# Two PSUM buffers each for the down product and the turned rows of the first expert loop

## The edit

The turned rows and the down product now use both banks 4 and 7. The down product of tile i goes to the first half of bank 7 (even i) or 4 (odd i), the turned rows of tile i to the second half of bank 4 (even) or 7 (odd). Each waits for the reader of two tiles back in place of one. Since a product and turned rows of another tile now lie in the same bank, four waits are added, so that no engine reads a bank while TensorE writes it: the down product of tile i waits for the copy of the turned rows of tile i+3; the reduction of tile i waits for the transposes of tile i+5 (TURN_AHEAD is 5); ScalarE's copy of the turned rows of tile i waits for the reduction of tile i-5; and at the loop's start the second turn comes behind a wait for the routing table in bank 7. What is computed, and the number and size of the instructions, stay the same.

```diff
--- before.py
+++ after.py
@@ -785,9 +785,10 @@
         PREFIX, TABLE, EXPERT = bank[2], bank[7], bank[0]
         EW = TILES * E0
         PE_AHEAD = 2
-        T_bank = bank[4].bitcast(F16)[:, 0:XW2]
+        TURN_AHEAD = DOWN_LAG + 3
+        T_banks = [bank[b].bitcast(F16)[:, 4 * D:4 * D + XW2] for b in (4, 7)]
         hidT_bank = [bank[5 + u][:, 0:H0] for u in range(2)]
-        y_bank = bank[7][:, 0:2 * D].rearrange("p (s d) -> p s d", s=2)
+        y_banks = [bank[b][:, 0:2 * D].rearrange("p (s d) -> p s d", s=2) for b in (7, 4)]
         MIX_BANK = (0, 1, 2, 3)
         REC_FROM, REC_EVERY = 14, 9
         LATE_FROM, LATE_EVERY = 2, 3
@@ -920,10 +921,10 @@
 
             def turn(i):
                 pe.wait_ge(sg(f"xg{i % XG}"), 16 * (i // XG + 1))
-                if i >= 1:
-                    pe.wait_ge(sg("xT"), i)
+                if i >= 2:
+                    pe.wait_ge(sg("xT"), i - 1)
                 for s in range(2):
-                    mm = pe.transpose(T_bank[:, s * D:(s + 1) * D], xg[:, i % XG, s * D:(s + 1) * D], ident16)
+                    mm = pe.transpose(T_banks[i % 2][:, s * D:(s + 1) * D], xg[:, i % XG, s * D:(s + 1) * D], ident16)
                 mm.then_inc(sg("xT_ps"), 1)
 
             def expert_of(i):
@@ -949,8 +950,10 @@
 
             def down(i, weights):
                 pe.wait_ge(sg("hid_low"), i + 1)
-                if i >= 1:
-                    pe.wait_ge(sg("y_sb"), i)
+                if i >= 2:
+                    pe.wait_ge(sg("y_sb"), i - 1)
+                pe.wait_ge(sg("xT"), min(i + TURN_AHEAD - 1, NT))
+                y_bank = y_banks[i % 2]
                 for c in range(C0):
                     hh, hl = (hidT[:, i % 2, s, c * P:(c + 1) * P] for s in range(2))
                     both = weights[:, :, 2 * H0 + c * P:2 * H0 + (c + 1) * P]
@@ -962,9 +965,10 @@
             pe.wait_ge(sg("w_low"), len(LOW_POOL))
             pe.wait_ge(sg("w_low_dve"), len(LOW_DVE) - len(LATE))
             at_of = {0: expert_of(0)}
-            for i in range(PE_AHEAD):
+            turn(0)
+            pe.wait_ge(sg("route_dve"), AFTER["dst_row"])
+            for i in range(1, PE_AHEAD):
                 turn(i)
-            pe.wait_ge(sg("route_dve"), AFTER["dst_row"])
             for i in range(NT + DOWN_LAG):
                 if i + PE_AHEAD < NT:
                     turn(i + PE_AHEAD)
@@ -1013,7 +1017,9 @@
                 act.wait_ge(sg("xT_ps"), i + 1)
                 if i >= 4:
                     act.wait_ge(sg("up_ps"), i - 3)
-                act.activation(xT[:, i % 4, :], T_bank, ACT.Copy).then_inc(sg("xT"), 1)
+                if i >= TURN_AHEAD:
+                    act.wait_ge(sg("y_sb"), i - TURN_AHEAD + 1)
+                act.activation(xT[:, i % 4, :], T_banks[i % 2], ACT.Copy).then_inc(sg("xT"), 1)
 
             def high(i):
                 act.wait_ge(sg("turned_ps0"), BATCH + i + 1)
@@ -1204,9 +1210,11 @@
 
             def keep(i):
                 dve.wait_ge(sg("y_ps"), i + 1)
+                if i + TURN_AHEAD < NT:
+                    dve.wait_ge(sg("xT_ps"), i + TURN_AHEAD + 1)
                 if i >= YR:
                     dve.wait_ge(sg(f"y_out{i % YR}"), 16 * (i // YR))
-                dve.tensor_reduce(y_sb[:, i % YR, :], y_bank.rearrange("p s d -> p d s"), AX, ALU.add
+                dve.tensor_reduce(y_sb[:, i % YR, :], y_banks[i % 2].rearrange("p s d -> p d s"), AX, ALU.add
                                   ).then_inc(sg("y_sb"), 1)
 
             for i in range(NT + 3):
```

## What the kernel has to compute

```python
def _L0_ffn_ref(x, Wr, br, Wgate, bgate, W1, W3, W2):
    B, T, D = x.shape                       # 16, 126, 128; experts E = 16, hidden H = 512
    xf = x.reshape(-1, D)
    tw = _routing_weights(xf, Wr, br, Wgate, bgate)
    out = jnp.zeros_like(xf)
    for e in range(E):
        h = jax.nn.silu(xf @ W1[e]) * (xf @ W3[e])
        out = out + tw[:, e:e + 1] * (h @ W2[e])
    return out.reshape(B, T, D)
...
h = h + _L0_ffn_ref(_layernorm(h, axis=-1), L0_ffn_Wr, L0_ffn_br, ...)
```

## Where the time went without the edit

| | us |
|---|---|
| time before, median of 3 (lowest, highest) | 1098.15 (1097.44, 1099.41) |
| profiled execution, its own time | 1101.8 |
| profiled execution, span | 1099.9 |
| PE busy in the span | 908.7 (83%) |
| DVE busy | 801.9 (73%) |
| ACT busy | 561.1 (51%) |
| POOL busy | 333.7 (30%) |
| first gate product (L937) to last down product (L957) starts | 242.4 to 500.4 |

### One profiled run, no edit

The page is one execution under the profiler, slowest core; times in us unless marked ns, Lnnn a source line. Parts: engine busy times, 40 slices in busy tenths (PEclk is TensorE's granted clock), DMA queues, the critical chain, the costliest instruction groups (busy, mean ns, idle before and its releaser), DMA issues.

```text
span 1099.9 us, 44553 instructions
## 1 busy us (share of the span) xinstructions
PE 908.7 (83%) x17230; PEld 729.1 (66%) x17230; DVE 801.9 (73%) x3087; ACT 561.1 (51%) x1629; POOL 333.7 (30%) x481
## 2 busy tenths in 40 slices
PE   3567768448777877882589999999999999989997
PEld 1246654325555555551389999999999999847786
DVE  3348885896655555565678888888888888864877
ACT  0446767206554544452345555555555555545886
POOL 0316664575555655551001111111111111020321
PEclk9767988559999999996699999999999999997999
DMA  7700005201221222215100000000000000002232
GB/s 225 274 13 2 0 1 202 61 18 37 64 62 45 63 66 63 63 35 162 29 4 2 0 0 0 0 0 0 0 0 0 0 0 0 1 1 88 95 141 76
DMA packets 26708, 52.08 MB, mean 47 GB/s; under 512 B 4528, under 2 KB 17816, under 8 KB 26648
## 3 DMA queue, kind: packets, MB, share of 16 engines
q1 hardware_dynamic: 21656, 41.04, 11.3%
q0 software_dynamic: 4992, 10.23, 3.6%
HBM read 44.02 MB, written 7.24 MB: 47 GB/s over the span
## 4 chain that ended last, share of the span: by engine, by line
PE 47%; issue 4%; DVE 2%; ACT 1%; DMA 0%; POOL 0%; DVEq 0%; ACTq 0%
PE quad L1330 19%; PE bank L1330 16%; PE quad L318 1%; PE bank L318 1%; PE quad L320 1%; PE quad L319 1%; PE bank L319 1%; PE bank L320 1%; PE quad L1345 1%; PE bank L1345 1%; PE quad L1646 1%; PE bank L1365 0%; PE bank L1659 0%; DVE post L1495 0%; PE bank L340 0%
## 5 line engine op out<-in xcount | busy, mean ns | idle before, releaser
L1330 PE MATMUL quad<-post,area 128*128 128x32 f16 (+1 forms) x7520 | 237.2, 182 | 2.8 <-DVE post L1540 2.7
L1330 PEld LDWEIGHTS quad<-post,area 128*128 128x128 f16 x7520 | 217.1, 96 | 16.1 <-DVE post L1540 5.5
L1330 PE MATMUL bank<-post,area 128*128 128x32 f16 (+1 forms) x6260 | 193.9, 180 | 6.7 <-DVE post L1540 4.4
L1330 PEld LDWEIGHTS bank<-post,area 128*128 128x128 f16 x6260 | 176.7, 96 | 18.2 <-DVE post L1540 5.1
L1313 POOL COPY post<-post 128x32 f32 (+1 forms) x126 | 31.6, 251 | 364.5 <-DVE post L1540 364.5
L1427 ACT ACTIVATE post<-post 128x96 f32<-128x96 f32 x252 | 71.3, 283 | 135.1 <-DVE post L1495 135.1
L868 POOL DMA_INDIRECT y_scratch<-area x78 | 77.1, 988 | 88.9 <-DVE area L1209 78.7
L1495 DVE TENSOR_REDUCE post<-bank 128x96 f32<-128x192 f32 x378 | 100.0, 265 | 5.2 <-PE bank L1330 4.9
L1495 DVE TENSOR_REDUCE post<-quad 128x96 f32<-128x192 f32 x378 | 100.0, 265 | 4.6 <-PE quad L1330 3.8
L957 PE MATMUL quad<-w0s,area 128*128 x312 | 61.3, 277 | 48.8 <-DVE area L1209 48.8
L1441 ACT ACTIVATE post<-post 128x32 f32<-128x32 f32 x252 | 57.7, 229 | 60.1 <-DVE post L1509 60.1
(11 more groups left out here) (255 smaller groups left out, 1959.6 us busy)
## 6 DMA issues: line engine op xcount, KB each, us to landing
w0s<-in_w SPq DMA_DIRECT2D x12, 768.0 KB, 11.4
area<-mask_scratch SPq DMA_DIRECT2D x7, 1008.0 KB, 4.6
area<-in_rec SPq DMA_DIRECT2D x7, 640.0 KB
post<-y_scratch SPq DMA_DIRECT2D x16, 252.0 KB
area<-in_w SPq DMA_DIRECT2D x4, 768.0 KB
post<-in_f SPq DMA_DIRECT2D x8, 256.0 KB, 4.5
area<-in_patches SPq DMA_DIRECT2D x1, 1488.4 KB
area<-in_taps SPq DMA_DIRECT2D x1, 1350.0 KB
```

The costliest lines, as they stand in the source:

```text
L1330: mm = pe.matmul(at[0][:, at[1] + out.start:at[1] + out.stop], rec_w[:, w, s, m * P:(m + 1) * P], operand, start=False, stop=False, skip_g ...
```

## A guess before measuring

The loop was taken to lose 48.8 us to TensorE's idle time ahead of the down product, with GpSimd's 2.57 us a tile as a floor; gaining 40% gave 1098 - 20 = 1078 us, range 1048 to 1104 us.

## Timing with the edit

Change in run time: +1.9%.

| | before | after |
|---|---|---|
| median, us (lowest to highest) | 1098.15 (1092.46 to 1100.65), 10 runs | 1118.57 (1111.78 to 1121.29), 9 runs |
| span of the profiled execution, us | 1099.9 | 1117.7 |
| first gate product to last down product, us | 258.0 | 277.1 |
| idle of TensorE in that loop, us | 50.0 | 52.4 |
| TensorE at half clock in that loop, us | 12.2 | 32.9 |

The changed kernel is slower: the ratio is 1.0187, 95% interval 1.0163 to 1.0211. The loop over the 78 tiles is 19.1 us longer, where the medians differ by 20.4 us and the two spans by 17.8; what lies behind the loop takes 599.5 us before and 600.9 after, so the loss is in the loop. The last row counts intervals between the first down matmuls of successive tiles (2.45 to 2.6, 2.6 to 2.75, over 4.5 us); of the others 38 before and 21 after lie between 2.75 and 4.5 us.

What follows compares the result with a forecast made beforehand.

Steps and rivals of the forecast that it cites:

- What holds the reduction is not the y bank: Expert-tile loop: the reduction's product had long been issued; its delay ends about 1 us after GpSimd's fetch, which the change leaves alone.
- So this wait should go: Down product: with two y buffers it waits for a reduction one whole tile (2.5 us) older, so its wait disappears.
- The 48.8 us: TensorE's total idle time ahead of the down product, put down to VectorE's reduction out of the one y bank; a ceiling.
- one tile of slack: With the reduction still held, TensorE has about one tile to spare, then waits for the gate instead of the y bank.
- the flat 40%: Estimated share of the 48.8 us idle ahead of the down product that would be gained: 1098 - 20 = 1078 us.
- The new link as a serial chain: ScalarE's copy of turned rows waits for the reduction (0.42 us); SiLU, gating and so the hidden transposes stand behind it.
- the strongest counter case: Loop: delay stays, reduction and hand-over add about 0.45 us in some 40 held tiles: 18 us more, 1116 us; slower 0.24.

## Review

### Why the prediction was wrong

The main cause of the outcome: the wait for the single y bank was where TensorE happened to stop, and not what stopped it, so doubling the bank could gain nothing, and its side effects were left as a loss of 20 us. What stopped it was that its own completion signals reached the other engines up to 2.5 us late, and once 3.9 us, in a pattern tied to GpSimd issuing two indirect DMAs a tile. With the fetches taken off GpSimd (plain DMAs of fixed rows from SyncE's queue, the gather by expert left out), none of the signals was late and the old kernel fell from 1094.9 to 1054.1 us; with the scatters taken off it instead, 5 of 333 were late and it fell from 1098.3 to 1057.8 us. A second y buffer does nothing about that. It let TensorE run one tile further and stop at the next wait: idle in the loop was 50.0 us before and 52.4 us after. On top came two costs, the half clock behind the longer gaps (32.9 us of it in place of 12.2) and a new ring between VectorE and ScalarE (reduction, copy of the turned rows, SiLU, gating, split, next reduction), which takes 2.64 us a tile where TensorE needs 2.50; and the loop went from 258.0 to 277.1 us, the kernel from 1098.15 to 1118.57 us.

How the 19.1 us divide, by the two traces: 2.4 us more idle; 20.7 us more at half clock (32.9 against 12.2), in which TensorE does half the work, so 10.3 us; the remaining 6.4 us fit the ring, 27 intervals of 2.64 in place of 2.50 us (27 x 0.14 = 3.8 us) and its share of the longer tiles. This division is worked out, not isolated run by run. What the runs isolate: the added wait of ScalarE's copy for VectorE's reduction, put alone into the old kernel, costs 0.57% (6 us); two buffers with the banks shared so that this wait isn't needed cost 0.83% (12 us); both, as in the change, 1.87% (20 us). What the half clock costs was not isolated by a run.

Point by point:

- "What holds the reduction is not the y bank": right. The reduction was held for 1.62 us after its product had been issued, and the runs without one of GpSimd's indirect DMAs show those holds gone.
- "So this wait should go": right, and worth nothing. The 48.8 us on the down product became 32.2 us on the same product, now waiting for the split of the hidden tile, and 20.2 us on the hidden transposes, waiting for the gating. The prediction had said that TensorE has one tile of slack and then waits for the gate, which is about what came, but no term of its sum priced that wait: the flat 40% stood for everything.
- "I take 40% of the 48.8 us as gained": this step failed. It treated idle time ahead of an instruction as the price of the wait named there, although the prediction itself had found the cause elsewhere and unchanged. All later engines hang on the same late signals, so the only thing that a deeper buffer could change was where TensorE stops. The gain was nil.
- The new link as a serial chain: right as a mechanism, wrong in size and place. The prediction had it add 0.45 us in each of 40 held tiles, 18 us, and gave 1116 us as the strongest counter case. The time came out 2.6 us from that, by another road. Alone in the old kernel the link took 6 us and not 18. The tiles that nothing holds went from 2.50 to 2.64 us, but the hold in the tile behind went from 1.62 to 1.03 us, and the pair came out no longer (6.41 us for 6.50); the loss shows in nine tiles in which VectorE also splits a weight tile (4.11 and 4.31 us for 3.61 and 3.81). With the late completions gone, two buffers with the link took 1067.7 us and without it 1047.8 us (0.9739 and 0.9535 of the kernel before, each in its own rounds): 20 us for the link.
- What the prediction left out: the clock. Before, all but one of the gaps in the steady part of the loop were below 2 us and the granted clock there was 0.99; the one of 2.56 us had 6.8 us at half clock behind it. After, ten gaps were above 2 us and the mean was 0.95; each of the eight stretches at 0.50 in that part, 3.4 us long, stands behind a gap of 2.15 to 2.60 us, or in one case behind gaps of 1.71 and 0.75 us in a row. Three of the ten gaps (2.17, 2.19 and 2.62 us) had no such stretch behind them. Two buffers without the link had 25.7 us at half clock in the same way.
- The range, 1048 to 1104 us, ended below the case of 1116 us that the prediction itself had worked out for a delay that stays as it is, and the delay did stay.

Why the added waits were there at all: the Trainium skill, PSUM — Partial Sum Buffer, section "PSUM bank collisions raise a hardware error", asks to guard PSUM by bank and quadrant and not by address, reads of ScalarE against reads of VectorE included. No run here shows a collision, as no kernel here allowed one. What the runs show is that the way the banks are shared decides who has to wait: rows and product of opposite parity needed ScalarE to wait for VectorE, those of the same parity needed only TensorE to wait.

Open: by what path GpSimd's indirect DMAs hold back TensorE's signals. In the kernel before, 24 of 27 groups of signals that come together come 0.1 to 0.4 us after the DMA engines begin to move the rows of an indirect DMA, in the changed kernel 13 of 22; that is a correlation and no run here separates descriptor writing, the DMAs' own semaphores and anything else.

### What to carry to other kernels

Idle time ahead of an instruction tells which wait ended last, not what the wait costs. Before a buffer is doubled, look at whether the reader that frees it started as soon as its own input was there; if it didn't, as with the reduction held for 1.62 us, the second buffer only moves the stop, here for 0 us gained, and one long gap in place of two short ones can cost the clock (32.9 for 12.2 us at half speed). Where buffers share a bank, choose the pairing so that the guards fall on the engine that writes both: with the signals on time the pairing alone was worth 20 us (1067.7 against 1047.8).

### What the runs showed of the hardware

- VectorE and ScalarE regularly saw a matmul's completion 2.5 us after its modelled end, and up to 3.9 us in the kernel before and 3.8 us in the changed one, while GpSimd issued a fetch and a scatter in each tile of about 2.5 us (2.57 us of issue). Signals queue up and then arrive together: in one case of the kernel before, five of them within 0.2 us after up to 2.49 us. With the fetches or the scatters on SyncE's queue, 0 of 347 and 5 of 333 signals were late, and the kernel gained 41 us of 1095 and 40 us of 1098. The Trainium skill, PSUM — Partial Sum Buffer, section "Engine vs sequencer instructions", says that an update attached to the engine's instruction fires on its completion; the 0.014 us of most signals agrees, the late ones do not, and here the measurement decides.
- In the changed kernel TensorE's granted clock fell to 0.50 (1.2 GHz) eight times for 3.4 us, each time behind a gap of 1.7 to 2.6 us in a loop that was busy otherwise. In the kernel before, where gaps of 1.3 us stood in every second tile, it fell once, for 6.8 us, behind the only gap above 2 us.
